# A graph attention kernel: two half sums of TensorE are moved from steps 8 and 10 to the steps in which a chunk is turned

**Trace summary.** One profiled execution on the slowest core, in us unless ns is written; L12 is line 12 of the kernel. 1 busy time (PEld: TensorE's weight loads), 2 busy tenths in 40 slices (PEclk: granted clock), 3 DMA queues, 4 the chain that ended last, 5 costly groups with the idle time before them and its releaser, 6 DMA issues.

```text
span 109.0 us, 2604 instructions; the slowest of 8 cores (106.2 to 109.0 us)
## 1 busy us (share of the span) xinstructions
PE 99.5 (91%) x938; PEld 34.4 (32%) x938; DVE 95.8 (88%) x118; ACT 88.6 (81%) x174; POOL 61.7 (57%) x103
## 2 busy tenths in 40 slices
PE   5956799999999999999999999999999999999940
PEld 2222525223343333333323333332333333333310
DVE  3698796487779999999999999999999999999282
ACT  0789357669988999999889999999988999999820
POOL 6139926960198942989989999985099300000040
PEclk9999855579999999999999999999999999999998
DMA  3929998544623389985054000000000100000001
GB/s 63 216 61 292 260 288 255 174 99 124 252 53 93 66 276 314 420 276 214 0 173 203 6 0 0 0 6 33 15 3 6 48 0 0 6 0 0 3 0 51
DMA packets 4335, 11.86 MB, mean 109 GB/s; under 512 B 866, under 2 KB 2914, under 8 KB 4322
## 3 DMA queue, kind: packets, MB, share of 16 engines
q1 hardware_dynamic: 3858, 11.40, 32.9%
q10 hardware_dynamic: 464, 0.30, 1.5%
HBM read 10.27 MB, written 0.39 MB: 98 GB/s over the span
## 4 chain that ended last, share of the span: by engine, by line
PE 76%; DVE 7%; ACT 6%; issue 3%; POOL 3%; ACTq 2%; DVEq 0%
PE ring_ps L1067 38%; PE ring_ps L1117 35%; ACT probs L695 3%; ACT L717 1%; ACTq L715 1%; DVE ring_ps L856 1%; ACTq L713 1%; POOL rstd L481 1%; PE ring_ps L1026 1%; DVE turned L873 1%; PE ring_ps L1016 1%; POOL mask L537 1%; DVE centred L789 1%; DVE normed_twice L815 1%; POOL parted L503 1%
## 5 line engine op out<-in xcount | busy, mean ns | idle before, releaser
L695 ACT ACTIVATE probs<-ring_ps 125x500 f32<-125x500 f32 x142 | 75.9, 585 | 7.7 <-PE ring_ps L1067 4.2
L856 DVE SCALAR_TENSOR_TENSOR ring_ps<-ring_ps,mask 125x1000 f32<-125x1000 f32 x62 | 70.8, 1202 | 4.5 <-PE ring_ps L1067 3.9
L1117 PE MATMUL ring_ps<-probs,feats 125*32 125x256 f32 (+1 forms) x576 | 46.2, 393 | 0.4 <-DVE turned L873 0.2
L1067 PE MATMUL ring_ps<-self_k,other_k 64*125 64x500 f16 (+1 forms) x146 | 31.8, 434 | 0.2 <-DVE ring_ps L856 0.2
L1067 PE MATMUL ring_ps<-self_4k,other_k 64*125 64x500 f16 (+1 forms) x146 | 29.2, 390 | 1.2 <-DVE self_4k L829 0.8
L537 POOL TENSOR_SCALAR mask<-adj_f 125x500 bf16<-125x500 f32 x36 | 21.3, 611 | 4.4 <-DMA adj_f<-adj_t 3.7
L1117 PEld LDWEIGHTS ring_ps<-probs,feats 125*32 125x32 f32 x576 | 11.5, 108 | 25.7 <-issue 15.0
L1067 PEld LDWEIGHTS ring_ps<-self_k,other_k 64*125 64x125 f16 x146 | 9.9, 132 | 29.9 <-DVE ring_ps L856 22.1
L1067 PEld LDWEIGHTS ring_ps<-self_4k,other_k 64*125 64x125 f16 x146 | 11.6, 137 | 3.3 <-ACT probs L695 1.5
L862 DVE SCALAR_TENSOR_TENSOR ring_ps<-ring_ps,mask 125x500 f32<-125x500 f32 x18 | 11.4, 681 | 0.8 <-PE ring_ps L1067 0.8
L603 POOL TENSOR_TENSOR res<-res,bias_sp 128x128 f32<-128x128 f32 x1 | 0.5, 453 | 19.4 <-DVE res L889 19.4
(11 more groups left out here) (103 smaller groups left out, 68.6 us busy)
## 6 DMA issues: line engine op xcount, KB each, us to landing
adj_f<-adj_t SPq DMA_DIRECT2D x8, 1000.0 KB, 7.9
adj_f<-adj_t SPq DMA_DIRECT2D x1, 750.0 KB, 4.5
x_sp<-x_spans SPq DMA_DIRECT2D x1, 384.0 KB, 11.6
x_sb<-x SPq DMA_DIRECT2D x1, 256.0 KB, 3.1
out<-res SPq DMA_DIRECT2D x2, 128.0 KB, 1.7
adj_f<-adj_t SPq DMA_DIRECT2D x1, 250.0 KB, 5.0
other_k<-high SPq DMA_DIRECT2D x4, 62.5 KB, 2.5
other_k<-low SPq DMA_DIRECT2D x4, 62.5 KB, 2.2
```

Source lines behind the costliest of these rows:

```text
L695: nc.scalar.activation(probs[:, i % RING, hh, :], bank_of(("score", i, hh))[0:P, 0:CN], ACT.Exp, scale=EXP_SCALE).then_inc(exp_made, 1)
L856: ins = nc.vector.scalar_tensor_tensor(both, both, 0.0, mask[:, i // PAIRS, :].unsqueeze(1).to_broadcast([P, 2, CN]), ALU.max, ALU.add)
L1067: ins = mm(bank_of(("score", i, 2 * half + hh))[0:P, part], other_k[rows(hh), m // JT, pr, tile(m % JT)], moving[rows(hh), c, pr, part], s ...
L1117: ins = mm(acc_of(c)[32 * h:32 * h + OC, part], feats[:, m, h, :], probs[:, (PAIRS * u + pr) % RING, hh, part], start=m == 0 and half == 0 ...
```

**Timings so far.**

| what | before |
|---|---|
| time, median of 3 | 111.78 us (110.08 to 112.08) |
| time of the profiled execution | 110.74 us |
| its span on the slowest core (core 4) | 109.0 us |
| spans of the 8 cores | 106.2 to 109.0 us |
| mean granted clock, core 4; the others | 0.949; 0.981 to 0.997 |
| TensorE busy | 99.5 us, 91% |
| VectorE busy | 95.8 us, 88% |
| ScalarE busy | 88.6 us, 81% |
| chain that ended last | PE 76%, DVE 7%, ACT 6% |

**Task.**

```python
h = relu(layernorm(x))
feats   = einsum('bnf,hfo->bhno', h, kernel)
f_self  = einsum('bnf,hfd->hbnd', h, attention_kernel)
f_other = einsum('bnf,hfd->hbdn', h, attention_kernel_2)
scores  = einsum('hbnd,hbdm->hbnm', f_self, f_other)
masked  = leaky_relu(adj * scores, 0.2) / sqrt(16) + where(adj == 0, -1e9, 0)
attn    = softmax(masked) * (adj != 0)
out     = x + relu(einsum('bhnm,bhmo->bhno', attn, feats) + bias)
```

**Change tried.** Steps 8 and 10 do no half sum, so from step 10 on every half sum comes two steps later than before. Step 28 does two, and the lag is one step more than before until step 51, which does two again; from there on the order is the old one. The last half sum of chunk 0 moves from step 25 to 27, that of chunk 1 from 49 to 50. Chunk 0 is turned after `relu_mask(28)` and no longer after `relu_mask(27)`; chunk 1 still after `relu_mask(51)`. In `IN_ORDER` the accumulator's bank of a chunk is still taken in steps 2, 26 and 50, and that of chunk 0 goes back to the ring behind step 28 instead of 27.

```diff
-SUM_LAG, TURN_LAG = 2, 3
+SUM_LAG = 2
+WITHOUT_SUM, TWICE_SUM = (8, 10), (28, 51)
+TURN_AT = {28: 0, 51: 1}
...
             if i % CHUNK_STEPS == SUM_LAG:
                 IN_ORDER.append(("acc", i // CHUNK_STEPS))
-            if i >= CHUNK_STEPS and i % CHUNK_STEPS == TURN_LAG:
-                IN_ORDER.append(("turned", i // CHUNK_STEPS - 1))
+            if i in TURN_AT:
+                IN_ORDER.append(("turned", TURN_AT[i]))
...
                 relu_mask(i)
                 if i == 1:
                     norm_eps(2)
-                if i >= CHUNK_STEPS and i % CHUNK_STEPS == TURN_LAG:
-                    turn(i // CHUNK_STEPS - 1)
+                if i in TURN_AT:
+                    turn(TURN_AT[i])
...
-                if i >= 2:
+                if i < SUM_LAG or i in WITHOUT_SUM:
+                    continue
+                for n in range(2 if i in TWICE_SUM else 1):
                     sum_half(half // 2, half % 2)
                     half += 1
```

**Effect.** Slower: a run takes 1.2% more time than it did.

The kernel with the change took 112.34 us (median of 20 runs, 111.38 to 112.92), the kernel before 111.63 us (median of 20, 110.08 to 112.23). The ratio is 1.0125, with a 95% interval of 1.0081 to 1.0170: slower, by less than 2%. The ratio and its interval come from the fast runs alone, while the medians, which differ by 0.71 us or 0.6%, are of all runs in either state.

A forecast was written before the change was run, and what follows sets the result against it. TensorE was taken to set the pace, VectorE and ScalarE each close to being the bound. The terms 0.22 + 0.15 - 0.2 made about 0.2 us faster on 111.78 us, so 111.6 us; range 109.8 to 112.4 us.

The forecast's parts named there:

- What bounds: Middle of the kernel: TensorE has no gap at 1.12 us a step, VectorE and ScalarE almost without idle time.
- Steps 8 and 10: Half sums of some 0.56 us leave: step 8 gives about 0.22 us, step 10 only moves TensorE ahead of VectorE.
- A faster VectorE up to step 27: Steps up to 27: if VectorE alone is slightly faster than 1.12 us, another 0 to 0.3 us gained.
- The loss at the turns: Both chunk turns: 0.1 us lost at each against today's loss, with the extra half sum fitting into the turn's delay.
- The wait of the turn: At a turn, VectorE may wait for the chunk's last half sum, now one step before: 0.05 to 0.45 us.
- The half sum itself: Turn steps: the extra half sum fits into TensorE's delay, next sum after 1.47 us instead of 1.12, similar two steps later.
- One bank short for a step longer: At chunk 0's turn: its ring is one bank short for a step longer; no separate size given.
- The other side: Strongest way to slower: both turns wait the full 0.45 us, TensorE idles behind them, time 112.3 us.

**Why the prediction was wrong.**

The forecast was no change to speak of, 111.6 us from 0.2 us gained; measured were 112.34 us, on the slower side. The range held the time, the direction was wrong.

**The main cause.** The change makes the last half sum of a chunk end only after VectorE is ready to turn the chunk, and the turn waits for it. VectorE, which has the turn's 0.63 us to do besides its masks, idled 0.69 us before the turn of chunk 0 and 0.41 us before that of chunk 1, where it had idled not at all. With the late turn alone (one half sum in the turn step, the last half sum of chunk 0 one step later than before) the eight steps around the turn (from second scores to second scores, as all stretches here) took 10.22 us instead of 9.66, exactly what the change takes. With the change's half sums left as they are and only the two turns put one step later, so that they don't wait, steps 5 to 70 took 76.57 us, against 77.12 with the change and 76.61 before: all of the loss is gone. Of that, 0.44 us came back at chunk 0 and 0.11 at chunk 1. There the second half sum, which TensorE does in the turn's step, costs 0.45 us even when no turn waits: it is the second cause, hidden behind the first.

**Step by step.**

- *What bounds.* That TensorE sets the pace in the middle, with VectorE and ScalarE close behind, was right: steps 12 to 26 took 15.75 us (1.125 a step) in both kernels, though TensorE had 1.1 us less to do ahead of them.
- *Steps 8 and 10.* The first step was put at 0.22 us, the second at nothing by itself. With a half sum taken from step 8 alone, steps 5 to 12 fell from 10.15 to 9.82 us, and with step 10 free as well to 9.57: 0.33 and 0.26 us. The sign was right, both terms were sized too low. For the first, ScalarE's idle time of 0.22 us was read as all that could come back. But in an unbroken row an exponential starts about 0.1 us before the one ahead of it has ended, so the gap had cost more than it shows: the exponential behind it started 0.80 us after the one ahead of it (29.48 to 30.28 in the kernel before) and now starts 0.47 us after it (26.96 to 27.43), 0.33 us less. For the second, TensorE was not level with VectorE there, as had been assumed, but late: `relu_mask(11)` had ended 1.14 us before its second scores started, and 0.18 us with the change. The limits were as said: ScalarE had no gap left, and TensorE then waited 0.27 us for VectorE. Of the 1.1 us taken out about half came back as time.
- *A faster VectorE up to step 27.* Put at 0 to 0.3 us and counted as 0.15, it gave nothing: steps 12 to 26 were unchanged. VectorE without waits is faster (1.105 us a step), but TensorE isn't.
- *The loss at the turns.* This is the step that failed. The extra half sum was said to fit into the delay that a turn brings anyway, with 0.1 us lost at each turn; it was 0.56. The wait of the turn, 0.05 to 0.45 us, was named and then counted at its low end. It was 0.41 us at chunk 1 and 0.69 at chunk 0, where it lay outside the range given, since the last half sum there also stands behind a pause of TensorE's. And it falls on an engine whose turn had already used up its slack: in the kernel before, without any wait of the turn, `relu_mask(28)` ended 0.07 us before its second scores started, and 0.05 us is the least that the traces show where they wait for it.
- *The half sum itself.* It doesn't fit in either. Around a turn the 0.66 us that TensorE lost before were two pauses, in the turn step and two steps on (1.45 and 1.43 us instead of 1.12), each of the first scores for a bank that ScalarE still read. In the kernel before, core 4 (the first line is the turn of chunk 1, which waits for nothing):

```profile
78.10 0.70 DVE L868 STREAM_TRANSPOSE turned<-ring_ps 128x512 f32<-128x512 f32 x1
...
79.06 0.16 PEld L1067 LDWEIGHTS ring_ps<-self_4k,other_k 64*125 64x125 f16 x2 [0.38 <-ACT probs L695]
...
79.45 0.62 PE L1117 MATMUL ring_ps<-probs,feats 125*32 125x244 f32 x8
...
81.65 0.16 PEld L1067 LDWEIGHTS ring_ps<-self_4k,other_k 64*125 64x125 f16 x2 [0.36 <-ACT probs L695]
```

  A pause stands ahead of the half sum in TensorE's order, so a second half sum behind it starts when the pause is over and adds its time. With the turns out of the way it cost 0.45 us in step 51 (the step of the first pause). In step 28, one step after the first pause, and in step 52 when it was moved there, it cost 0.12 us, since TensorE was then late enough for the second pause to fall away. Away from the turns it cost 0.42 us.
- *Why the two don't add up.* Late turn alone 0.56 us (tried at chunk 0), second half sum alone 0.45 and both together 0.56 at chunk 1: they run side by side on two engines and end almost together, the half sums at 77.96 and the second scores that wait for VectorE starting at 78.00. So undoing either by itself shows little or nothing there: with one half sum put ahead of the pause and the turn left late, the stretch stayed at 10.22 us.
- *One bank short for a step longer.* Chunk 0's ring was said to be so. Wrong: following the list `IN_ORDER` gives every score the same bank, freed by the same use before it, in both kernels.
- *The other side.* The strongest way to slower was both turns waiting the full 0.45 us, at 112.3 us. The way was right, and it had far too small a weight; that the number came so near 112.34 us is in part luck. The turns waited 0.69 and 0.41 us, steps 8 and 10 gave 0.58 us where that sum had 0.37 for the steps up to 27, and 0.2 us of the measured difference doesn't come from the steps at all. The weight could have been better: the order of turn and half sum could be read from the diff, and the timeline of before had the starts to place them by.

**What the steps don't explain.** They make 0.51 us, 0.46% of the time; the medians of all runs differ by 0.71 us, and the interval of the ratio begins at 0.8%. In both profiles the time after step 70 is the same 8.5 us, so the rest lies in the time before step 5, which differs from core to core by up to 4 us with the clock granted there, and which the slowest of eight cores sets. The change touches nothing ahead of step 8, so I take it for chance, but no run here shows that. The times of the 20 runs speak for it. They lie in groups, before six at 110.89 to 111.02 us and nine at 111.97 to 112.23, with the change three at 111.38 to 111.48 and ten at 112.49 to 112.92. Each group lies some 0.5 us higher with the change, which is what the steps give, and more of its runs fell in the upper one.

The Trainium skill, "Perfetto Trace Analysis", § Optimization Strategy, says to find the gaps on the engine that one optimizes for and to ask which semaphore ends them, and that a repeated gap can mean too little PSUM. This trace fits both: the two pauses at each turn, in steps of 1.45 and 1.43 us, come while the order gives the scores six banks and no longer seven, and ScalarE's reads end them. That the count of banks makes them was read from the order of banks and the releaser, and not tried by itself.

**What to carry to other kernels.**

Before filling a "gap" of the pacing engine, find the instruction that waits there and what ends its wait: work queued behind that instruction doesn't fill the gap, it follows it. When work is postponed, look at who consumes its end result; here a delay of the half sums changed nothing in the steps between the turns and cost 0.56 us where another engine read the finished accumulator. Where undoing one part changes nothing, undo the second as well before calling either harmless: two waits that end at the same moment hide each other. And an idle time in a profile can be less than what it costs: the 0.22 us here were worth 0.33.

**What the runs showed of the hardware.**

A half sum takes about 0.56 us from its start to the second scores behind it, and directly behind another one it adds less: 1.55 us for a step with two in a row against 1.12 with one, so 0.42 us for the second. Put apart, with the first scores between them, the step took 1.83 us where the pair in a row took 1.57 (step 28, turns moved), 0.26 us more for the same matmuls.

VectorE without waits is 0.02 us a step faster than the pace of 1.125 us where a mask is one instruction; the change's core 4 has four `relu_mask` from 39.68 to 44.10, 4.42 us or 1.105 each:

```profile
39.68 4.52 DVE L858 SCALAR_TENSOR_TENSOR ring_ps<-ring_ps,mask 125x1000 f32<-125x1000 f32 x4
44.10 1.26 DVE L864 SCALAR_TENSOR_TENSOR ring_ps<-ring_ps,mask 125x500 f32<-125x500 f32 x2
```

Where the two banks of a step aren't neighbours, the mask is two instructions and took 1.26 us (44.10), so the lead comes back more slowly still. In the kernel before `relu_mask` usually ends 0.30 to 0.37 us before its second scores start. With the change it ended 0.05 us before them in step 29, after the turn of chunk 0, and 0.27 us before them in step 51, 22 steps later.
